# A mixture-of-experts tail on one core: results placed in token order during the expert stage and summed in PSUM, in place of a gather and a VectorE sum behind it

**Trace summary.** How to read it: one execution, slowest core, us unless ns; L and a number is a source line. 1 busy time by engine, 2 the same in 40 slices (tenths; PEclk the granted TensorE clock), 3 DMA queues, 4 the chain that set the end, 5 groups by cost and what they waited for, 6 DMA issues and landing times. The chain is left out here.

```text
span 959.9 us, 20114 instructions
## 1 busy us (share of the span) xinstructions
PE 815.3 (85%) x6077; PEld 747.4 (78%) x6078; DVE 559.5 (58%) x1511; ACT 334.8 (35%) x879; POOL 500.3 (52%) x409
## 2 busy tenths in 40 slices
PE   5787999999999999998750899999999999999200
PEld 4576998999899999997650799999999999999200
DVE  1454577776777767776735545554554555455366
ACT  1443565556655565555522111111111111111100
POOL 2453575666657666666644997182581700000474
PEclk9899999999999999999955899999999999999755
DMA  6115322222222222211112443322311221110243
GB/s 202 51 43 194 126 74 65 63 73 61 74 63 64 76 62 69 64 55 55 56 48 67 141 148 142 142 70 110 147 33 33 77 76 33 33 33 22 60 132 115
DMA packets 50997, 78.05 MB, mean 81 GB/s; under 512 B 11252, under 2 KB 43116, under 8 KB 49940
## 3 DMA queue, kind: packets, MB, share of 16 engines
q1 hardware_dynamic: 42432, 41.24, 14.2%
q0 software_dynamic: 6896, 35.39, 10.7%
q10 hardware_dynamic: 1636, 1.03, 0.4%
HBM read 45.84 MB, written 17.17 MB: 66 GB/s over the span
## 5 line engine op out<-in xcount | busy, mean ns | idle before, releaser
L1185 DVE CAST act_high<-L 128x512 fp32r<-128x512 f32 x86 | 53.7, 625 | 168.1 <-PE L L1313 168.1
L1067 POOL TENSOR_TENSOR w_high<-raw,nil 128x5376 fp32r<-128x5376 f32 x7 | 64.0, 9148 | 78.3 <-PE L L1291 78.3
L358 POOL TENSOR_TENSOR ot_low<-work,ot_high 128x216 fp32r<-128x216 f32 x44 | 28.4, 645 | 128.5 <-ACT ot_high L487 128.5
L1289 PE MATMUL L<-w_high,act_high 128*128 x301 | 92.1, 306 | 0.0
L347 POOL TENSOR_TENSOR work<-work 108x768 f32<-108x768 f32 x44 | 69.6, 1581 | 30.6 <-DMA work<-work 30.6
L1291 PE MATMUL L<-w_high,act_low 128*128 x301 | 85.1, 283 | 0.0
L1290 PE MATMUL L<-w_low,act_high 128*128 x301 | 85.0, 282 | 0.0
L788 PE MATMUL L<-work 128*128 128x128 f32 x616 | 80.9, 284 | 4.3 <-ACT xt_high L457 3.0
L1069 POOL TENSOR_TENSOR w_low<-raw,w_high 128x5376 fp32r<-128x5376 f32 x7 | 82.6, 11803 | 0.5
L788 PEld LDWEIGHTS L<-work 128*128 128x128 f32 x616 | 74.4, 197 | 8.9 <-ACT xt_high L457 7.3
L1116 ACT ACTIVATE sg<-Y 128x384 f32<-128x384 f32 x43 | 21.1, 491 | 148.2 <-PE Y L1291 148.2
(11 more groups left out here) (225 smaller groups left out, 2383.3 us busy)
## 6 DMA issues: line engine op xcount, KB each, us to landing
raw<-in_expert_w POOLq DMA_DIRECT2D x8, 2688.0 KB, 9.5
work<-work SPq DMA_DIRECT2D x396, 36.0 KB
work<-in_patches SPq DMA_DIRECT2D x22, 324.0 KB, 3.0
xa<-expert_rows_in SPq DMA_DIRECT2D x43, 128.0 KB, 2.0
expert_rows_out<-rr SPq DMA_DIRECT2D x22, 128.0 KB, 1.7
expert_rows_out<-hc SPq DMA_DIRECT2D x21, 128.0 KB, 1.7
residual<-res SPq DMA_DIRECT2D x22, 108.0 KB
raw<-residual POOLq DMA_DIRECT2D x1, 2304.0 KB, 10.8
```

Source lines behind the costliest of these rows:

```text
L358: P.tensor_tensor(ot_parts[l][1][:], ot[l], ot_parts[l][0][:], ALU.subtract).then_inc(ot_low[l], 1)
L1067: P.tensor_tensor(h, raw[e % RAW][:], nil[:].to_broadcast([128, EXPERT_COLS]), ALU.add).then_inc(high_part, 1)
L1185: V.tensor_copy(high, src).then_inc(high_done, 1)
L1289: T.matmul(ps, x[0], w_high, start=start, stop=False)
```

**Starting point.**

- time, median of 3: 964.9 us (963.75 to 965.4)
- the profiled execution: 961.84 us, span 959.9 us
- PE busy: 815.3 us, 85%
- DVE busy: 559.5 us, 58%
- ACT busy: 334.8 us, 35%
- POOL busy: 500.3 us, 52%
- mean granted TensorE clock: 0.931

**Computes.**

```python
h = _rmsnorm(x, ln2_w)
probs = softmax(h @ router_w)
topv, topi = top_k(probs, 2)
topv = topv / sum(topv)
weights = sum(one_hot(topi, 8) * topv[..., None], axis=-2)
gate, up = einsum('bsd,edm->bsem', h, w_gate), einsum('bsd,edm->bsem', h, w_up)   # m = 896
act = silu(gate) * up * weights[..., None]
moe = einsum('bsem,emd->bsd', act, w_down)
return layernorm(x + moe)
```

**Modification.**

- Each row that is scattered to `xs` carries two more floats: the place that its result is to have in token order (token number, plus 2304 for the second expert) and its gate weight. ScalarE makes a second copy of the rows for this, and the arrays that held slots and weights for the last stage go away, with their trip through DRAM.
- In the expert stage SyncE loads the two extra columns of a tile with a DMA of its own, and ScalarE multiplies the result by the gate weight as it copies it out of PSUM.
- Behind its last weight split GpSimd fetches each stored tile again and scatters its rows to `yk` in token order, first and second experts apart, with four buffers; the last tile is scattered straight from SBUF. Rows that belong to no token have a place out of bounds and are dropped.
- The last stage loads `yk` in nine batches of two plain DMAs of 256 KB (three buffers). TensorE adds residual, first and second expert result in a PSUM bank by three products with the identity (float32, 512 columns each); the eight residual products can go ahead. VectorE takes the statistics from PSUM, ScalarE writes the normalised rows, SyncE stores them.

```diff
+YRING = 3
...
-    xs = nc.dram_tensor("expert_rows_in", [XS_ROWS, DIM], f32, kind="Internal").ap()
+    xs = nc.dram_tensor("expert_rows_in", [XS_ROWS, DIM + 2], f32, kind="Internal").ap()
     ys = nc.dram_tensor("expert_rows_out", [TILES * TILE, DIM], f32, kind="Internal").ap()
-    routing = nc.dram_tensor("routing", [GROUPS * ROWS, 6], f32, kind="Internal").ap()
+    yk = nc.dram_tensor("token_rows_out", [2 * TOKENS, DIM], f32, kind="Internal").ap()
...
-        h2 = [sb(f"h2_{i}", [128, DIM]) for i in range(2)]
+        h2k = [[sb(f"h2_{k}_{i}", [128, DIM + 2]) for i in range(2)] for k in range(2)]
+        h2 = [h2k[0][i][:, 0:DIM] for i in range(2)]
...
-        info = sb("info", [128, GROUPS, 6])
-        w_all, place_all, exp_all = (info[:, :, c:c + 2] for c in (0, 2, 4))
-        info_t = sb("info_t", [128, OUT_TILES, 6])
-        slot_all = sb("slot_all", [128, OUT_TILES, 2], u32)
+        dw = sb("dw", [128, TILES, 2])
...
+                      [(h2k[k][i][:, DIM:DIM + 1], row_ids[2 * k + i]) for k in range(2) for i in range(2)]
...
+                        pool.wait_ge(gated, alone(pool, s - 4))
                         for k in range(2):
                             P.indirect_dma_start(xs, bass.IndirectOffsetOnAxis(slot[1 - par][0:rows, k:k + 1], 0),
-                                                 h2[1 - par][0:rows], None).then_inc(scattered[1 - par], 16)
+                                                 h2k[k][1 - par][0:rows], None).then_inc(scattered[1 - par], 16)
...
+                        A.activation(h2k[1][par][0:rrows, 0:DIM], h2[par][0:rrows], ACT.Copy)
...
-                        g = row_of(s - 4, step)
+                        for k in range(2):
+                            d = h2k[k][par][0:rrows, DIM:DIM + 1]
+                            A.activation(d, d, ACT.Copy, bias=float(2 * ROWS))
                         act.wait_ge(top_d, s - 3)
                         A.activation(rt[0:rrows, 1:2], top[0:rrows, 0:1], ACT.Exp, bias=top[0:rrows, 1:2],
                                      scale=-1.0).then_inc(gap_exp, 1)
-                        act.wait_ge(top_i, s - 3)
-                        A.activation(exp_all[0:rrows, g].rearrange("p o k -> p (o k)"), topi[0:rrows, 0:2], ACT.Copy)
                         act.wait_ge(gap_exp, s - 3)
                         A.activation(rt[0:rrows, 2:3], rt[0:rrows, 1:2], ACT.Copy, bias=1.0).then_inc(gate_sum, 1)
                         act.wait_ge(gate_inv, s - 3)
-                        A.activation(w_all[0:rrows, g, 1], rt[0:rrows, 1:2], ACT.Copy,
+                        A.activation(h2k[1][par][0:rrows, DIM + 1:DIM + 2], rt[0:rrows, 1:2], ACT.Copy,
                                      scale=rt[0:rrows, 3:4]).then_inc(gated, 1)
...
-                        V.tensor_reduce(place_all[0:rows, g].rearrange("p o k -> p (o k)"), hit[0:rows], AX.X, ALU.add)
...
-                        V.reciprocal(w_all[0:rows, g, 0], rt[0:rows, 2:3])
+                        V.reciprocal(h2k[0][par][0:rows, DIM + 1:DIM + 2], rt[0:rows, 2:3])
...
+        yrow = raw[1][:, 0:YRING * 4 * DIM].rearrange("p (i k g d) -> p i k g d", i=YRING, k=2, d=DIM)
+        banks = [X[:, 0], X[:, 1], Y[:, 0], Y[:, 1]] + [b[:] for b in Lb]
+        stats, mvs = sb("stats", [128, BATCHES, 2, 6]), sb("mvs", [128, BATCHES, 2, 2])
+        lnv, root, ve, tq, uq, inv, off = (sb(n, [128, BATCHES, 2, 1]) for n in ("lnv", "root", "ve", "tq", "uq", "inv", "off"))
+        cidx = [sb(f"cidx{i}", [128, 1], u32) for i in range(4)]
+        yt = sb("yt", [128, 4, DIM])
...
-                    sp.dma_start(xg[par][:], xs[bass.ds(row, TILE), :]).then_inc(x_loaded[par], 16)
+                    sp.dma_start(xg[par][:], xs[bass.ds(row, TILE), 0:DIM]).then_inc(x_loaded[par], 16)
+                    sp.dma_start(dw[:, row_of(j, at)].rearrange("p o c -> p (o c)"), xs[bass.ds(row, TILE), DIM:DIM + 2])\
+                      .then_inc(dw_loaded[par], 16)
...
+                for b in range(BATCHES):
                     sp.wait_ge(out_ready, 2 * b + 2)
-                    sp.dma_start(out[row_of(b * 2 * TILE, at_, 2 * TILE), :].rearrange("(g r) d -> r g d", r=TILE),
-                                 sums[:, row_of(2 * b, at_, 2)]).then_inc(out_stored, 16)
-
-                batches(sp, put)
+                    sp.dma_start(out[b * 2 * TILE:(b + 1) * 2 * TILE, :].rearrange("(g r) d -> r g d", r=TILE),
+                                 sums[:, 2 * b:2 * b + 2]).then_inc(out_stored, 16)
                 sp.wait_ge(out_stored, 16 * BATCHES)
...
-                pool.dma_start(routing.rearrange("(g r) c -> r g c", r=ROWS), info[0:ROWS]).then_inc(info_moved, 16)
...
-                pool.dma_start(info_t[:], routing[0:TOKENS, :].rearrange("(g r) c -> r g c", r=TILE)).then_inc(info_moved, 16)
...
-                pool.wait_ge(slots_moved, 1)
-
-                def gather(b, par, at_):
-                    if past(4 * b - 4):
-                        pool.wait_ge(summed, 4 * b - 4)
-                    P.tensor_copy(cidx[par][:].rearrange("p g k -> p (g k)"),
-                                  slot_all[:, row_of(2 * b, at_, 2)].rearrange("p g k -> p (g k)")).then_inc(idx_ready, 1)
-                    pool.wait_ge(idx_ready, alone(pool, b + 1))
-                    for i in range(2):
-                        for k, y in enumerate(ys_in[par]):
-                            P.indirect_dma_start(y[:, i], None, ys,
-                                                 bass.IndirectOffsetOnAxis(cidx[par][:, i, k:k + 1], 0))\
-                             .then_inc(gathered[par], 16)
-
-                batches(pool, gather)
+
+                def fetch(j, i, at):
+                    par = i % 2
+                    if past(j - 3):
+                        pool.wait_ge(y_placed[i], 4 * j - 4 * i)
+                    if at == TILES - 1:
+                        pool.wait_ge(dw_loaded[par], 8 * j + 16 - 8 * par)
+                        P.tensor_copy(cidx[i][:], dw[:, row_of(j, at), 0]).then_inc(idx_ready, 1)
+                        return
+                    pool.wait_ge(y_stored[par], 8 * j + 16 - 8 * par)
+                    pool.dma_start(yt[:, i], ys[row_of(j * TILE, at, TILE), :]).then_inc(y_fetched[i], 16)
+                    P.tensor_copy(cidx[i][:], dw[:, row_of(j, at), 0]).then_inc(idx_ready, 1)
+
+                def place(j, i, at):
+                    if at is None or at + 3 < TILES:
+                        fetch(j + 3, (i + 3) % 4, None if at is None else at + 3)
+                    pool.wait_ge(idx_ready, alone(pool, j + 1))
+                    if at == TILES - 1:
+                        pool.wait_ge(y_copied, TILES)
+                        src = yb[at % 2][:]
+                    else:
+                        pool.wait_ge(y_fetched[i], alone(pool, 4 * j + 16 - 4 * i))
+                        src = yt[:, i]
+                    P.indirect_dma_start(yk, bass.IndirectOffsetOnAxis(cidx[i][:, 0:1], 0), src, None,
+                                         bounds_check=2 * TOKENS - 1, oob_is_err=False)\
+                     .then_inc(y_placed[i], 16)
+
+                for j in range(3):
+                    fetch(j, j, j)
+                for j in range(4):
+                    place(j, j, j)
+                with pool.Fori(4, TILES - 7, 4) as j:
+                    for i in range(4):
+                        place(j + i, i, None)
+                for j in range(TILES - 7, TILES):
+                    place(j, j % 4, j)
+                for i in range(4):
+                    pool.wait_ge(y_placed[i], 16 * ((TILES - 1 - i) // 4 + 1))
+                for b in range(BATCHES):
+                    if b >= YRING:
+                        pool.wait_ge(bank_sum, b - YRING + 1)
+                    for k in range(2):
+                        r0 = k * TOKENS + b * 2 * TILE
+                        pool.dma_start(yrow[:, b % YRING, k], yk[r0:r0 + 2 * TILE, :].rearrange("(g r) d -> r g d", r=TILE))\
+                            .then_inc(y_in[b % YRING], 16)
...
-                def copy_y(par, n):
+                def copy_y(par, n, at):
+                    act.wait_ge(dw_loaded[par], 8 * n + 8 - 8 * par)
                     act.wait_ge(y_ready, n + 1)
                     if past(8 * n - 8 - 8 * par):
                         act.wait_ge(y_stored[par], 8 * n - 8 - 8 * par)
-                    A.activation(yb[par][:], Lb[3][:, 0:DIM], ACT.Copy).then_inc(y_copied, 1)
+                    A.activation(yb[par][:], Lb[3][:, 0:DIM], ACT.Copy, scale=dw[:, row_of(n - 1, None if at is None else at - 1), 1]).then_inc(y_copied, 1)
...
-                def root_of(b, par, at_):
+                copy_y((TILES - 1) % 2, TILES, TILES)
+
+
+                A.preload_act_table_set("natural_log_exp_and_others")
+
+                def put_rows(b):
+                    act.wait_ge(refined, min(6 * b + 7, 6 * BATCHES))
+                    for i in range(2):
```

(149 more changed lines are left out.)

6 lines of the change are left out of this document (removed).

**Predicted.** GpSimd's issuing bounds the stretch behind the expert stage; reordering moves under that TensorE-bound stage. Last scatter landed by 898.5 us, plus 3, 27 and 7 us, ends near 936 us, against 960; predicted 942 us (932 to 952).

**Outcome.** Change in run time: +2.0%.

| | before | after |
|---|---|---|
| time, median | 965.01 us (963.75 to 965.4) | 984.14 us (982.0 to 987.79) |
| ratio after to before | | 1.0204, 95% interval 1.0172 to 1.0236 |
| the profiled execution | 961.84 us, span 959.9 us | 982.0 us, span 980.4 us |
| PE / DVE busy | 815.3 / 559.5 us | 844.8 / 533.6 us |
| ACT / POOL busy | 334.8 / 500.3 us | 354.9 / 547.4 us |

A forecast was written before the change was run, and what follows sets the result against it.

The forecast's parts named there:

- Where the kernel before was bound: Behind the expert stage: GpSimd's issuing bounds 36 gathers in 50 us, VectorE close behind; last batch adds some 12 us.
- The time of the new last stage: After the last scatter lands: 3 us first landing, nine batches in 27 us, 7 us for statistics, rows and store.
- The 3.0 us a batch: Last stage, each 512 KB batch: issue near 2.5 us, TensorE 1.4 to 1.7 us, up to 3.4 at lower clock.
- The load on the stages before: Attention stage: ScalarE, about half idle, copies the rows for each group; 2 us allowed in all.
- The pace of the reordering: Under the expert stage: GpSimd free from 763 us, 2.9 us a tile, 43 tiles ending near 888 us.
- the strongest on the other side: Under the expert stage: placing takes 4.5 us a tile or more, backlog to 957 us, end near 990; slower 0.04.

**Why the prediction was wrong, and what set the time.**

The prediction was 942 us (932 to 952), faster with a chance of 0.94; measured were 984.14 us against 965.01 us before. The main cause is one wait: GpSimd fetched each tile into the buffer whose scatter it had issued just before, so it stood still until that scatter had landed, 75.8 us in all. Point by point:

**Where the kernel before was bound: right.** The prediction said that GpSimd's issuing of gathers bounds the stretch behind the expert stage. It issued 36 gathers in 51 us (the last at 948.8 us, where I had read 947.5), TensorE did nothing, and GpSimd waited for VectorE to free a buffer once, for 0.3 us. With only the last tile placed, and the plain loads and the identity sums in place of gathers and the VectorE sum, the kernel took 936.23 us beside 966.14 us of the kernel before in the same comparison: taking the gathers from behind the expert stage is worth up to 30 us.

**The time of the new last stage: right within a few us.** I had put about 37 us from the landing of the last scatter to the end. It took 34.3 us in the changed kernel, from the first load to the last instruction. By parts, I had put 3 us for the first landing, nine batches of 3.0 us and 7 us behind them; measured were 4.0 us from the first load to the first product, 23.6 us for the products of the nine batches (2.6 us each) and 6.6 us behind them. The 3.0 us a batch came near it partly by luck, since both costs that it was to cover were off. Issuing a batch's two loads took 1.4 us of GpSimd and not 2.5 us. TensorE's two products of 512 columns for a batch were put at 1.4 to 1.7 us at full clock and up to 3.4 us at the lower one; in the chain of waits they took 3.38 us for the first batch and 2.0 us for a later one:

```profile
950.17 3.38 PE X L1339 x4
...
960.08 2.00 PE L L1339 x4
```

The granted clock was 0.50 (1.2 GHz) when the first batch came, after 45 us without a matmul, and 1.00 (2.4 GHz) from 955 to 975 us. Ahead of five of the batches TensorE waited 0.3 to 1.3 us for the load, while the DMA engines were busy for 0.83 to 0.94 of the time between 955 and 970 us, at 250 to 303 GB/s.

**The load on the stages before: right.** I had allowed 2 us for the copies in the attention stage and nothing for the traffic under the expert stage. The first expert product starts 1.3 us later (532.64 against 531.33 us), and the copy of the last result 1.9 us later (896.96 against 895.07 us). So the traffic under the expert stage hardly slowed it: from the first product to that copy it took 364.3 us, and 363.7 us before.

**The pace of the reordering: wrong, and this is the step that failed.** I had GpSimd fetch a tile, copy its places and scatter it every 2.9 us, by adding an issue of 0.55 us, an index copy and an issue of 1.0 us with the gaps between them, so that it would be done near 888 us, in time for the last tile. As a sum of GpSimd's own work this was even too high, since without the wait it is 2.2 us. But it took the four buffers to hide every landing. They don't: the fetch of tile j+3 is issued first in the turn of tile j, into the buffer of tile j-1, and GpSimd had issued that tile's scatter just before. It stood still for 2.2 us in each turn of the loop, which took 4.3 us, and for 75.8 us in all, and so the first load of the last stage went out at 946.1 us. The prediction had the last scatter landed at about 898.5 us. These 47.6 us between them, less some 3 us for a shorter last stage, are the 44 us between the predicted end of the span (936 us) and the measured one (980.4 us).

That this wait is the main cause is shown from both sides. With the fetch two tiles ahead in place of three, four buffers as before, the pace was 2.2 us a tile, the fetches' waits for a landed scatter 1.0 us in all, and the time 939.03 us, 45 us below the changed kernel. With the scatter of a tile issued ahead of the fetch, and nothing else changed, it was 939.08 us. With two tiles ahead but three buffers the wait of about 2.3 us a tile was back and the time 993.95 us. So the change is worth about 27 us against the kernel before when the wait is taken out of it (939.03 against 966.14 us), and the wait costs it about 45 us.

I had named this way out as the strongest on the other side ("4.5 us a tile or more, through landing waits of the four buffers", ending near 990 us), and given slower only 0.04. The measured 4.0 us a tile over all turns, 4.3 us in the loop, and 984 us are close to it. The diff had all that was needed to see it: the buffer's number (j+3) mod 4 equals (j-1) mod 4, and the wait stands ahead of the scatter of tile j. GpSimd's indirect scatters in the first stage of the kernel before had a median of 2.7 us from issue to landing. An estimate: 2.7 us from the start of one scatter, 0.5 us until the fetch starts, 0.55 and 0.2 us for it and the index copy, and a gap of 0.35 us are 4.3 us a tile; 42 turns are 181 us, and from a start near 764 us they end near 945 us, where 943.4 us were measured. That is in part luck: the first scatter came only at 775.75 us, and the turns outside the loop took 3.7 us or less, and these two errors, of 12 and 13 us, cancel.

The Trainium skill ("DMA: Bandwidth & Descriptors", section "Anatomy of one DMA — SWDGE (gpsimd) path") says that a DMA issued by GpSimd has a fixed part of about 2.0 us, most of it the confirmation that the last byte is written, and that a wait on a semaphore is made by the issuing sequencer, not by the DMA engines. This case agrees: the 128 KB scatters landed 2.1 to 2.8 us after their start, 2.5 us in the median, and GpSimd issued nothing while it waited.

**Left out of the prediction:** the 2.3 MB load of the residual stands ahead of the first fetches in GpSimd's queue, and the first scatter had to wait until 775.75 us, where I had GpSimd at work on the tiles from 763 us on. With that load moved to ScalarE's queue, beside the fetch two tiles ahead, the first scatter came at 767.3 us and the time stayed at 939.44 us, because at 2.2 us a tile GpSimd catches up with the expert stage anyway. In the changed kernel the backlog never clears, so those 8 us should count in full among the 47.6 us; moving the load alone there was not tried.

**Still open:** in the kernel with the fetch two tiles ahead the last scatter issues 3.3 us later than where only the last tile is placed. The last result itself was 1.05 us later there; the rest is that the scatters of tiles 39 to 41 queue behind the fetch of tile 41 and ahead of the last one. A kernel without this queue was not tried. Open is also why the kernel with three buffers took 4.2 us a tile over all turns, where the changed kernel took 4.0 us.

**What to carry to other kernels.**

For a ring of n buffers that one engine fills and drains, write down which issue each wait depends on: a fetch n-1 tiles ahead, issued before the current tile is drained, waits for the drain issued last, and puts a full landing into every turn. Here it did so with four buffers and with three; the argument does not depend on their number. Look one tile less ahead, or issue the drain first. A pace for an engine that issues DMAs is the larger of the sum of its issues and the loop through the landings, and a pace that must just keep up with another stage needs both of them worked out.

**What was new of the hardware.**

- GpSimd can keep up a plain 128 KB fetch and an indirect 128 KB scatter every 2.2 us over 34 tiles, with issues of 0.55 and 1.02 us; I had expected 2.9 us. With a landing of about 2.46 us inside the turn the same pair costs 4.3 us in the loop and 3.7 us where the turns are written out.
- Fetching and scattering under the expert stage cost that stage 0.6 us (364.3 us from the first product to the last result's copy, 363.7 us before), though the DMA engines were busy for 0.30 of the time in place of 0.14 between 740 and 893 us, at 94 in place of 45 GB/s.
